# Attention and Fourier layer on one core: normalized tokens of batches 1 to 3 split into two halves and transposed by DMA instead of TensorE

**Profiler page.** How to read it: one execution, slowest core, us unless ns; L and a number is a source line. 1 busy time by engine, 2 the same in 40 slices (tenths; PEclk the granted TensorE clock), 3 DMA queues, 4 the chain that set the end, 5 groups by cost and what they waited for, 6 DMA issues and landing times.

```text
span 1324.6 us, 42390 instructions
## 1 busy us (share of the span) xinstructions
PE 1261.9 (95%) x17494; PEld 813.5 (61%) x17494; DVE 1148.6 (87%) x2934; ACT 1195.0 (90%) x1484; POOL 1149.1 (87%) x715
## 2 busy tenths in 40 slices
PE   4679999999999999999999999999999999999995
PEld 2146666666666666666666666666666666666665
DVE  6899999898889989888889998888988988888955
ACT  5669999999999999998999999999899999999894
POOL 8369899988888999988899999998899899988891
PEclk8789999999999999999999999999999999999998
DMA  6712333322233332223333322333322243332101
GB/s 187 191 56 53 79 93 93 93 76 66 57 83 93 109 93 76 67 48 90 93 93 92 98 70 52 93 93 93 84 67 58 72 124 93 93 80 61 46 18 33
DMA packets 69793, 109.65 MB, mean 83 GB/s; under 512 B 11008, under 2 KB 33536, under 8 KB 69600
## 3 DMA queue, kind: packets, MB, share of 16 engines
q1 hardware_dynamic: 68960, 106.08, 30.2%
q10 hardware_dynamic: 640, 0.86, 0.3%
HBM read 53.06 MB, written 3.24 MB: 43 GB/s over the span
## 4 chain that ended last, share of the span: by engine, by line
PE 59%; POOL 21%; ACT 10%; issue 5%; DVE 3%; SPq 2%; DMA 1%; DVEq 0%; ACTq 0%; POOLq 0%
POOL PP L962 19%; PE st L783 14%; PE pre L783 7%; PE pv L798 6%; PE pv L800 6%; PE pv L799 6%; PE aux L823 4%; PE st L765 4%; ACT PP L902 4%; PE aux L853 3%; ACT P L884 3%; PE pre L765 2%; ACT ys L938 2%; PE aux L844 2%; PE aux L834 1%
## 5 line engine op out<-in xcount | busy, mean ns | idle before, releaser
L962 POOL TENSOR_TENSOR PP<-P,PP 128x1024 f16<-128x1024 f32 x509 | 1072.6, 2139 | 134.0 <-ACT PP L902 130.8
L902 ACT ACTIVATE PP<-P 128x1024 f16<-128x1024 f32 x509 | 522.1, 1055 | 1.0
L1001 DVE CUSTOM_DVE_ANT_0 st<-st,toep 128x1024 f32<-128x1024 f32 x342 | 421.5, 1246 | 11.2 <-issue 9.6
L798 PEld LDWEIGHTS pv<-V,PP 128*128 128x128 f16 x4032 | 372.8, 99 | 86.6 <-issue 62.1
L798 PE MATMUL pv<-V,PP 128*128 128x65 f16 x4032 | 412.3, 193 | 0.0
L799 PE MATMUL pv<-V,PP 128*128 128x64 f16 x4032 | 411.1, 193 | 0.0
L800 PE MATMUL pv<-V,PP 128*128 128x65 f16 x4032 | 410.0, 195 | 0.0
L799 PEld LDWEIGHTS pv<-V,PP 128*128 128x128 f16 x4032 | 374.5, 97 | 24.6
L884 ACT ACTIVATE P<-st 128x1024 f32<-128x1024 f32 x339 | 344.5, 1025 | 41.5 <-DVE st L1013 31.4
L800 PEld LDWEIGHTS pv<-V,PP 128*128 128x128 f16 x4032 | 374.9, 97 | 0.0
L783 PE MATMUL st<-q,k 128*128 128x512 f16 x1364 | 343.4, 381 | 5.8 <-ACT P L884 4.5
(11 more groups left out here) (184 smaller groups left out, 1369.9 us busy)
## 6 DMA issues: line engine op xcount, KB each, us to landing
toep<-brow_d SPq DMA_DIRECT2D x64, 480.0 KB, 4.7
q<-hiT SPq DMA_DIRECT2D x128, 128.0 KB, 2.4
k<-hiT SPq DMA_DIRECT2D x124, 128.0 KB, 2.3
near<-erow_d SPq DMA_DIRECT2D x64, 154.0 KB, 4.4
q<-loT SPq DMA_DIRECT2D x64, 128.0 KB, 2.4
k<-loT SPq DMA_DIRECT2D x64, 128.0 KB, 2.4
k<-far_d SPq DMA_DIRECT2D x62, 64.0 KB, 2.1
ys<-L_attn_x SPq DMA_DIRECT2D x7, 512.0 KB, 5.9
```

What stands on the lines that cost most here:

```text
L798: nc.tensor.matmul(acc, PP[:, u % 2, j, 0, part], v[:, DH:2 * DH + 1], start=(j == 0), stop=False)
L902: nc.scalar.activation(PP[:, u % 2, j, 0, :], src, ACT.Copy).then_inc(ph_done, 1)
L962: nc.gpsimd.tensor_tensor(PP[:, u % 2, j, 1, :], P32[:, a % RING, :], PP[:, u % 2, j, 0, :], ALU.subtract).then_inc(lo_done, 1)
L1001: nc.vector.tensor_tensor_reduce(out=banks[:, :], in0=banks[:, :], in1=toep[:, u % 3, 128 * tile:128 * tile + N], scale=1.0, scalar=-3.0e3 ...
```

**Starting point.**

| | before |
|---|---|
| time, median of three runs | 1327.17 us (1326.88 to 1327.38) |
| the profiled execution | 1326.46 us, its span 1324.6 us |
| busy, share of the span | PE 95%, ACT 90%, DVE 87%, GpSimd (POOL) 87% |
| busy from 140 to 180 us | PE 39.84, ACT 38.41, DVE 36.52, POOL 36.37 of 40 us |
| busy from 380 to 420 us | PE 40.00, ACT 36.85, DVE 36.40, POOL 35.42 of 40 us |
| granted TensorE clock in both stretches | 1.00 of full |
| copies of `aux` to `xh` (L953, ACT) | 6 of 0.596 us (median) |
| subtractions to `xl` (L1102, DVE) | 6 of 0.681 us (median) |
| DMA engines, busy share from 140 to 380 us | 0.30 to 0.33 |

**Reference program.**

```python
x = L0_attn_x                                    # (4, 1024, 128) f32
def attn(x):                                     # 16 heads of 64
    q = heads(x @ Wq); k, v = heads(split(x @ Wkv))
    dots = einsum('bhid,bhjd->bhij', q, k) * 64 ** -0.5 + rel_bias(rel_emb, 1024)
    return merge(einsum('bhij,bhjd->bhid', softmax(dots), v)) @ Wo + bo
def ffn(x):                                      # over the 128 features
    return real(ifft(einsum('bnd,do->bno', fft(x), w_real + 1j * w_imag))) + bias
x = x + layernorm(attn(layernorm(x)))
x = x + layernorm(ffn(layernorm(x)))
```

**Modification.** The normalized tokens are split while they still have tokens on partitions: ScalarE, right after scaling a job, copies its four tiles to an f16 tile `high` (a new tile of 128x512), and GpSimd, at the place of its small operations (`a`), subtracts to get the low half, which it writes as f16 over the job's own f32 tokens in `ys`. In the next slot SyncE, between its transfers of k and of the row maxima, issues two transposing DMAs, `high` to `xh` and the low half to `xl`. TensorE's transposes, ScalarE's copy from `aux` and VectorE's subtraction of these six jobs are gone, with their turns of `aux`. Before it overwrites `high`, ScalarE waits for the transposes of the job before; TensorE waits for a batch's four transposes before it projects the first pair of that batch.

```diff
 ...
 ACT_FIRST = {'H': -2, 'q': 5, 'E': 0, 'x': 0, 'n': 0, 'v': 2, 't': -2}
-DVE_ORDER = 'RNqRRNqNNqGRqNRNsNRGNxNmRRRRNvNGNRvNRzRRNyRRNyGmN'
-DVE_FIRST = {'R': 10, 'N': -1, 'q': 4, 'G': -3, 's': 0, 'x': 0, 'm': 1, 'v': 2, 'z': 0, 'y': -2}
+DVE_ORDER = 'RNqRRNqNNqGRqNRNsNRGNNmRRRRNvNGNRvNRzRRNyRRNyGmN'
+DVE_FIRST = {'R': 10, 'N': -1, 'q': 4, 'G': -3, 's': 0, 'm': 1, 'v': 2, 'z': 0, 'y': -2}
 POOL_ORDER = 'LLLLLLLLLaLLLLLLL'
 POOL_FIRST = {'L': 0, 'a': 0}
-SP_ORDER = 'TTWQKmmOX'
-SP_FIRST = {'T': 2, 'W': 1, 'Q': 1, 'K': 1, 'm': 1, 'O': 0, 'X': 0}
+SP_ORDER = 'TTWQKDmmOX'
+SP_FIRST = {'T': 2, 'W': 1, 'Q': 1, 'K': 1, 'm': 1, 'O': 0, 'X': 0, 'D': 0}
 LAST_U = UNITS - 1
 ...
 ADD = {slot: place for place, slot in enumerate(slot for slot in JOBS if JOBS[slot][0] in (0, 2))}
-FED = {slot + 2 for slot in JOBS if JOBS[slot][0] in ('x', 1)}
+FED = {slot + 2 for slot in JOBS if JOBS[slot][0] == 1}
 FINAL = max(JOBS)
 USED = {'s': set(JOBS), 'n': {slot + d for slot in JOBS for d in (0, 1)} - {FINAL + 1}, 'x': FED,
-        'z': {slot for slot in FED if slot >= PAIRS}, 'a': (set(JOBS) | {slot + 1 for slot in ADD}) - {FINAL, FINAL + 1},
+        'z': FED, 'a': (set(JOBS) | {slot + 1 for slot in JOBS if slot in ADD or slot < TOKENS}) - {FINAL, FINAL + 1},
+        'D': {slot + 2 for slot in range(TOKENS)},
         'X': set(ENDED.values()), 'O': {slot + PAIRS for slot in ENDED.values()} - {FINAL + 2}}
 ...
         OT = sb("OT", [128, 512], f32)
+        high = sb("high", [128, 512], f16)
         mcol = sb("mcol", [128, 2, NT], f32)
 ...
         low_in = [sem(f"low_in{i}") for i in range(2)]
+        token_high, token_low = sem("token_high"), sem("token_low")
+        tokens_in = sem("tokens_in")
         pre_done = sem("pre_done")
 ...
 
+            def low_of(b, half):
+                group = b * NT + 4 * half
+                return ys[:, group:group + 4, :].rearrange("p g d -> p (g d)").bitcast(f16)[:, 0:512]
+
             def sp_toep(sp, u):
 ...
                 if b == 0:
-                    sp.wait_ge(aux_free, AUX['x', TOKENS + 1] + 1)
+                    sp.wait_ge(token_low, TOKENS)
                 elif b == 1:
 ...
                 sp.dma_start(ys[:, of(FRESH[b]), :], xv[:, of(b), :]).then_inc(fresh_in[b], 16)
+
+            def sp_turn(sp, slot):
+                job = slot - 2
+                kind, b, half = JOBS[job]
+                at = b * N + 512 * half
+                sp.wait_ge(token_low, job + 1)
+                for src, dst in ((high[:, :], xh), (low_of(b, half), xl)):
+                    sp.dma_start_transpose(dst[:, at:at + 512].rearrange("d (g t) -> d g t", g=4), src).then_inc(tokens_in, 16)
 
 ...
                     pe.wait_ge(m_copied, 1)
+                if s % (4 * PAIRS) == 0:
+                    wait(pe, tokens_in, 64 * (n // PAIRS))
                 for i, (w, xx) in enumerate(((wh, xh), (wl, xh), (wh, xl))):
 ...
                     last.then_inc(norm_done, 1)
+                    if kind == 'x':
+                        job = slot - 1
+                        act.wait_ge(norm_done, job + 1)
+                        wait(act, tokens_in, 32 * job)
+                        nc.scalar.activation(in_tiles(high[:, :]), ys[:, group:group + 4, :], ACT.Copy).then_inc(token_high, 1)
                 if slot in JOBS:
 ...
                 act.wait_ge(aux_done, AUX['x', slot] + 1)
-                if kind == 'x':
-                    at = b * N + 512 * half
-                    nc.scalar.activation(xh[:, at:at + 512], aux[:, :], ACT.Copy).then_inc(xh_done, 1)
-                else:
-                    group = SPARE[b] * NT + 4 * half
-                    nc.scalar.activation(ys[:, group:group + 4, :], in_tiles(aux[:, :]), ACT.Copy).then_inc(aux_free, 1)
+                group = SPARE[b] * NT + 4 * half
+                nc.scalar.activation(ys[:, group:group + 4, :], in_tiles(aux[:, :]), ACT.Copy).then_inc(aux_free, 1)
 
 ...
 
+
+            def pool_split(pool, job):
+                kind, b, half = JOBS[job]
+                group = b * NT + 4 * half
+                pool.wait_ge(token_high, job + 1)
+                nc.gpsimd.tensor_tensor(low_of(b, half), ys[:, group:group + 4, :].rearrange("p g d -> p (g d)"),
+                                        high[:, :], ALU.subtract).then_inc(token_low, 1)
 
 ...
 
-            def dve_tokens(dve, slot):
-                kind, b, half = JOBS[slot - 2]
-                if kind != 'x':
-                    return
-                at = b * N + 512 * half
-                dve.wait_ge(xh_done, JOB[slot - 2] + 3)
-                nc.vector.tensor_tensor(xl[:, at:at + 512], aux[:, :], xh[:, at:at + 512], ALU.subtract).then_inc(aux_free, 1)
-
 
 ...
                         sp_tokens(sp, index)
+                    elif what == 'D':
+                        sp_turn(sp, index)
                     elif what == 'O':
 ...
                     else:
+                        if index - 1 in range(TOKENS):
+                            pool_split(pool, index - 1)
                         if index - 1 in ADD:
 ...
                         dve_mix(dve, index)
-                    elif what == 'x':
-                        dve_tokens(dve, index)
                     else:
 ...
```

**Estimate beforehand.** The prediction took TensorE, busy 39.84 of 40 us, to set the pace, ScalarE close behind. Six periods at 0.44 us returned less 0.1 us given back make 2.0 us: 1327.2 - 2.0 = 1325.2 us, range 1322.5 to 1338 us.

**Effect.** Run time stayed within half a per cent, up by 0.4%.

The kernel with the change takes 1332.05 us against 1326.97 us before, a ratio of 1.004 (95% interval 1.003 to 1.0049): slower by about 5 us, or 0.4%. The profiled execution took 1331.36 us, its span is 1329.6 us. The times of kernels are medians of fast runs, which leaves out one run of the kernel without transposing DMAs, of 3802.29 us.

The account below looks back on a forecast made before the run.

Parts of the forecast that it names:

- TensorE sets the pace, so its 0.44 us of transposes per period come back: Token periods: TensorE, busy 39.84 of 40 us, sets the pace; removing four transposes saves 0.44 us in each of six periods.
- the bound: Token periods: a job costs 0.60 us at most, six cost 3.6 us, and the change can hardly give more.
- ScalarE gains a copy and loses one, so that it comes out even: ScalarE per job: loses 0.60 us, gets back a copy estimated at 0.55 us behind its scaling, so gains nothing.
- GpSimd's subtraction hides in 3.6 us of idle time per 40 us: GpSimd: a new subtraction of 1.07 us, mostly hidden in 3.6 us idle per 40, slightly delaying the exponentials' low halves.
- 0.1 us per period for both: Token periods: about 0.1 us given back per period for ScalarE's new copy and GpSimd's subtraction together.
- The strongest way to be slower: ScalarE's new copy waits for the previous job's transposes, stopping five times for 4 us: about 1345 us; slower overall, chance 0.28.

**Why the prediction was wrong.**

The outcome first: the change cost 5 us, where a gain of 2 us was forecast, because in the periods in which tokens are split GpSimd became the engine that sets the length of a period. Its new subtraction of 1.16 us (forecast as 1.07 us), with ScalarE's new copy of 0.63 us in front of it, raised such a period from 38.8 to 39.7 us, read from one q issue to the next. With the subtraction cut to 4 columns the period was 39.1 us, with the copy cut 39.3 us, with both cut 38.65 to 38.95 us, without the transposing DMAs 39.7 us, as with them. That 1332.05 us lies inside the stated range of 1322.5 to 1338 us was luck: the range reached up for a wait on the transposing DMAs that did not occur, and not for GpSimd's work.

Point by point:

- *TensorE sets the pace, so its 0.44 us of transposes per period come back.* Right as far as it went. TensorE's transposes are on the chain of waits before; with both new operations cut, two of four periods were 38.65 and 38.69 us against 38.80 us, though 0.21 us of the shortened copy still lay in the chain. But the bound held only while nothing else became longer than TensorE's path. The chain before held VectorE's old subtraction too, for 0.41 us, and that gave nothing back, which the prediction did not work out: ScalarE was no readier, as it began the exponential behind it 0.93 us after the one before it, and 0.96 us (146.16 to 147.12 us) in the kernel with GpSimd's subtraction cut. From the chain before, and ScalarE's order of time before:

```profile
146.48 0.41 DVE xl L1102
...
146.51 1.02 ACT L884 ACTIVATE P<-pre 128x1024 f32<-128x1024 f32 x1 [0.20 <-DVE pre L1013]
147.44 1.02 ACT L884 ACTIVATE P<-st 128x1024 f32<-128x1024 f32 x1
```

- *ScalarE gains a copy and loses one, so that it comes out even.* This is a step that failed. The old copy out of PSUM, at 141.99 us, was not on the chain: ScalarE still waited 0.20 us for VectorE behind it, at 146.51 us. The new one stands behind the scaling, between it and the exponentials that both TensorE and GpSimd wait for, and costs its whole 0.63 us (0.55 us was forecast). With GpSimd's subtraction cut, the period was 39.10 us: 38.80 - 0.44 + 0.63 = 38.99 us, and some 0.1 us for letting the scaling end first (1.65 us on the chain, before 1.53 us). The prediction had seen that the scaling is on the chain, and priced the place at next to nothing.
- *GpSimd's subtraction hides in 3.6 us of idle time per 40 us.* This is the step that decided. Of that idle time 2.04 us is one gap per period in which ScalarE, by its fixed order, has no new piece for GpSimd, and some 0.7 us is short gaps between GpSimd's instructions; both stayed. What new work could fill were two gaps, of 0.54 and 0.41 us, together less than the 1.16 us that were added. And the new copy, behind the scaling, opened a gap of 0.78 us where GpSimd had had none (0.35 us with the copy cut). Added up this is 1.16 - 0.54 - 0.41 + 0.78 = 0.99 us, and the period grew by 0.92 us. The term "0.1 us per period for both" measured 0.92 + 0.44 = 1.36 us, if the transposes' 0.44 us are counted as returned.
- *The strongest way to be slower: ScalarE stops for the transposes of the job before.* Wrong as the cause. Each transposing DMA took 1.22 to 1.88 us of SyncE's time and landed in 2.3 to 4.0 us; ScalarE's copy never waited for one in the changed kernel: in the period from 135.55 us the second was issued at 147.44 us and the copy started at 152.97 us. Leaving the transposes out left the time at 1331.49 us. The wait exists, but it showed only where other edits had moved the period about: 0.28 us once with both new operations cut, 0.7 us once with the subtraction on VectorE.

How GpSimd's lag reaches the end is shown too. ScalarE may be four exponentials ahead. When the scaling and the copy hold it up, GpSimd uses up what lies ready and stands still; afterwards GpSimd is behind, the four buffers are full, and ScalarE waits for it. With a fifth buffer, and GpSimd's work in these periods unchanged (the load of the output weights was left out to make room), those waits were gone and the period was 39.04 to 39.14 us, as with the subtraction cut. So it was GpSimd's work together with the four buffers, not the work alone, that made GpSimd the limit; the 0.3 us that remain above 38.80 us are the path through ScalarE's copy.

Moving the subtraction to VectorE did not settle anything: it took 1.53 us there, on the path through the biases, and the kernel took 1333.48 us, with periods of 39.88 to 40.56 us.

**What to carry to other kernels.**

An engine's idle share is no room for new work until you know what each gap waits for: here 2.04 us of GpSimd's idle time per period belonged to ScalarE's order, only 0.95 us in two gaps was free, and the new work on ScalarE opened another gap of 0.78 us. When work moves from one engine to another, price it where it lands (which op stands behind it, and who waits for that op), not by the net busy time of the engine. Between two engines that are both nearly full, look at the ring of buffers as well: here one more buffer shortened the period as much as leaving out the 1.16 us of new work did (39.1 in place of 39.7 us).

**What the runs showed of the hardware that was not expected.**

- VectorE's subtraction of 128x512 with both operands in SBUF took 1.53 us while GpSimd was at work, against 0.68 us for the one with an operand in PSUM. GpSimd's two instructions around it took 4.67 us in place of 4.23 us. The Trainium skill, SBUF — State Buffer, section "SBUF: two separate sides", says that a VectorE operation with two SBUF inputs and a GpSimd operation that reads SBUF, as these do, share a pair of ports which one of them holds for its whole instruction. The two durations agree with that; no run here had such a subtraction without GpSimd beside it.
- GpSimd's subtraction of 512 columns took 1.16 us, a little over half of the 2.14 us for 1024.
- With five exponential buffers the later periods with normalization jobs also became shorter, from 39.15 to 38.40 us in the ones compared. The kernel before had waits of ScalarE for GpSimd there (1.9 us in five places from 481 to 560 us), the one with five buffers had none, so that the four buffers were a limit of the kernel before as well. Whether a fifth buffer alone would shorten the kernel before was not run, and how much of the 1312.99 us is due to the buffer, and how much to the load that was left out, was not separated.
